# Two of a head's 64 table gathers as single-row transfers with byte offsets, shared by SyncE and ScalarE

**Profiler page.** How to read it: one execution, slowest core, us unless ns; L and a number is a source line. 1 busy time by engine, 2 the same in 40 slices (tenths; PEclk the granted TensorE clock), 3 DMA queues, 4 the chain that set the end, 5 groups by cost and what they waited for, 6 DMA issues and landing times.

```text
span 10267.9 us, 163257 instructions
## 1 busy us (share of the span) xinstructions
PE 7364.3 (72%) x29040; PEld 5620.2 (55%) x29040; DVE 5564.4 (54%) x23827; ACT 4097.5 (40%) x12195; POOL 7658.0 (75%) x8075
## 2 busy tenths in 40 slices
PE   6777767777677776767767677676776767777666
PEld 4555555555555555555555555555555555555544
DVE  5555555555555555555555555555555555555543
ACT  3433444344344443434444344443443444334323
POOL 3777777777777777777777777777777777777777
PEclk8888889888888888988888888898888888888888
DMA  2334333333333333343333333333333333333333
GB/s 77 107 107 114 107 113 108 107 113 107 113 108 108 112 107 114 108 113 107 107 113 108 114 107 107 114 108 113 107 107 113 108 113 107 107 114 108 108 107 102
DMA packets 447971, 1114.81 MB, mean 109 GB/s; under 512 B 146851, under 2 KB 180003, under 8 KB 446532
## 3 DMA queue, kind: packets, MB, share of 16 engines
q0 software_dynamic: 387120, 1057.61, 36.2%
q1 hardware_dynamic: 59796, 46.36, 1.6%
HBM read 1099.19 MB, written 4.19 MB: 107 GB/s over the span
## 4 chain that ended last, share of the span: by engine, by line
POOL 67%; issue 23%; PE 5%; DVE 3%; POOLq 1%; ACT 1%; DMA 0%; SPq 0%; DVEq 0%; ACTq 0%
POOL rows L309 67%; PE bank L455 2%; PE bank L468 0%; PE bank L395 0%; DMA rows<-table,row_i 0%; PE bank L385 0%; PE bank L397 0%; POOLq L306 0%; PE bank L366 0%; DVE pick L960 0%; DVE pick L963 0%; DVE row_f L966 0%; PE bank L427 0%; PE bank L437 0%; PE bank L471 0%
## 5 line engine op out<-in xcount | busy, mean ns | idle before, releaser
L309 POOL DMA_INDIRECT rows<-table,row_i x8065 | 7656.7, 949 | 2591.7 <-issue 2448.7
L455 PE MATMUL bank<-rows,diag 128*128 128x256 f32 x16384 | 4501.7, 440 | 1612.6 <-DMA rows<-table,row_i 1605.2
L455 PEld LDWEIGHTS bank<-rows,diag 128*128 128x128 f32 x16384 | 3655.7, 226 | 2425.4 <-issue 1616.3
L652 ACT ACTIVATE diag<-ident,wgt 128x128 f32<-128x128 f32 x8192 | 2441.3, 389 | 3.4 <-DVE wgt L981 3.4
L658 ACT ACTIVATE kv<-bank 128x256 f32<-128x256 f32 x512 | 195.6, 382 | 4451.7 <-PE bank L455 4451.7
L918 DVE MAX8 half<-bank 128x8 f32<-128x128 f32 x1024 | 255.8, 290 | 2007.7 <-PE bank L437 1994.5
L960 DVE TENSOR_TENSOR pick<-bank,pos 128x864 f32<-128x864 f32 x512 | 541.4, 1057 | 17.6
L963 DVE TENSOR_TENSOR pick<-pick,bank 128x864 f32<-128x864 f32 x512 | 539.4, 1054 | 17.7
L966 DVE TENSOR_REDUCE row_f<-pick 128x16 f32<-128x864 f32 x512 | 539.1, 1053 | 17.7
L468 PE MATMUL bank<-kT,qT 128*128 128x128 f32 (+3 forms) x1024 | 424.7, 500 | 172.3 <-DVE kT L999 172.3
L665 ACT ACTIVATE prob<-bank,nrow 128x128 f32<-128x128 f32 (+3 forms) x512 | 269.8, 527 | 648.5 <-DVE nrow L987 648.5
(11 more groups left out here) (132 smaller groups left out, 7944.5 us busy)
## 6 DMA issues: line engine op xcount, KB each, us to landing
rows<-table SPq DMA_DIRECT2D x16256, 1.0 KB
rows<-table,row_i POOLq DMA_INDIRECT x8065
adj_sb<-adjT SPq DMA_DIRECT2D x16, 1024.0 KB, 6.1
xb<-x_in SPq DMA_DIRECT2D x16, 256.0 KB, 6.6
out<-yb SPq DMA_DIRECT2D x15, 256.0 KB, 2.8
w_sb<-w SPq DMA_DIRECT2D x2, 1024.0 KB
rows<-wpkT SPq DMA_DIRECT2D x1, 512.0 KB
rows<-keysT SPq DMA_DIRECT2D x1, 512.0 KB
```

What stands on the lines that cost most here:

```text
L309: pool.indirect_dma_start(rows[:, GROUP * ring + k, :], None, table, bass.IndirectOffsetOnAxis(ap=row_i[:, par, t, GROUP * g + k:GROUP * g ...
L455: last = mm(kv_ps[:, 0:2 * D], diag[:, t % 2, k, :], rows[:, slot, :], start=(k == 0), stop=(k == TOPK - 1))
L652: last = A(diag[:, t % 2, k, :], ident[:, :], ACT.Copy, scale=wgt[:, par, t, k:k + 1])
```

**Old kernel.**

| what | value |
|---|---|
| time, median of 3 runs | 10268.94 us (10268.53 to 10269.13) |
| profiled execution, its own time | 10269.66 us |
| its span | 10267.9 us |
| granted TensorE clock, mean | 0.862 |
| GpSimd busy | 7658.0 us (75%) |
| TensorE matmuls busy | 7364.3 us (72%) |
| VectorE busy | 5564.4 us (54%) |
| ScalarE busy | 4097.5 us (40%) |
| chain that ended last | GpSimd 67%, issue 23%, TensorE 5%, VectorE 3% |

**Task.**

```python
HEADS = 8; NUM_KEYS = 128; NUM_KV = NUM_KEYS ** 2; FINAL_TOPK = 16
q = (x @ Wq).reshape(b, n, HEADS, DIM) * DIM ** (-0.5)
kv_scores, indices = _pk(x, Wq_pk, pk_keys)          # (16, 512, 8, 16): softmaxed weights and row numbers
offsets = jnp.arange(HEADS, dtype=indices.dtype) * NUM_KV
ind = indices + offsets[None, None, :, None]
k = jnp.einsum('bnhk,bnhkd->bnhd', kv_scores, keys_table[ind])
v = jnp.einsum('bnhk,bnhkd->bnhd', kv_scores, values_table[ind])
sim = jnp.einsum('bihd,bjhd->bhij', q, k)
attn = jax.nn.softmax(jnp.where(causal, sim, neg), axis=-1)
out = jnp.einsum('bhij,bjhd->bhid', attn, v)
return out.transpose(0, 2, 1, 3).reshape(b, n, HEADS * DIM) @ Wo
```

**Change tried.** A second slot, 14 of tile 1, is taken from GpSimd for each head but the first: 62 gathers a head instead of 63. The two slots' 256 rows are fetched as single-row transfers, in eight blocks of 32: six by SyncE (all of slot 14, half of slot 15), two by ScalarE, one ahead of the copy of tile 2's combined rows and one ahead of that of tile 3. VectorE scales the two columns of row numbers by 1024 and transposes them, so that the registers hold byte offsets, and source and target are addressed as bytes. Each slot has a semaphore of its own.

```diff
--- before.py
+++ after.py
@@ -8,6 +8,7 @@
 F32 = mybir.dt.float32
 I32 = mybir.dt.int32
 U32 = mybir.dt.uint32
+U8 = mybir.dt.uint8
 ALU = mybir.AluOpType
 ACT = mybir.ActivationFunctionType
 AX = mybir.AxisListType
@@ -34,9 +35,14 @@
 GROUP = 8
 GROUPS = TOPK // GROUP
 RING = NT * GROUPS
-SPT, SPK = 1, TOPK - 1
-SP_RING = GROUPS * SPT + SPK // GROUP
-SP_ROWS = 16 * P
+FAR_T, FAR_K, FAR = 1, TOPK - 2, 2
+FAR_SLOT = TOPK * FAR_T + FAR_K
+FAR_RING = FAR_SLOT // GROUP
+FAR_ROWS = 16 * P
+ROW_BYTES = 4 * 2 * D
+SP_SHARE = [(0, 0), (0, 32), (0, 64), (0, 96), (1, 0), (1, 32)]
+ACT_SHARE = [(1, 64), (1, 96)]
+ACT_BEFORE_COPY = [[], [], ACT_SHARE[:1], ACT_SHARE[1:]]
 HEADS = B * NH
 HX = D + 2
 
@@ -121,7 +127,8 @@
         pick = sb("pick", [P, TOPK, NC])
         row_f = sb("row_f", [P, TOPK])
         row_i = sb("row_i", [P, 2, NT, TOPK], U32)
-        sp_index = sb("sp_index", [P, 2, 2 * TOPK], U32)
+        far_row = sb("far_row", [P, 32], U32)
+        far_at = sb("far_at", [P, 2, 32], U32)
         wexp = sb("wexp", [P, 2, NT, TOPK])
         wsum = sb("wsum", [P, 2, NT])
         wrec = sb("wrec", [P, NT])
@@ -131,6 +138,8 @@
         prec = sb("prec", [P, NT])
 
 
+        rows_bytes = rows[:, :, :].bitcast(U8)
+        table_bytes = table.bitcast(U8).rearrange("r c -> (r c)")
         wpkT_sb = rows[0:DK, 0:8, :].rearrange("p a b -> p (a b)")
         keysT_sb = rows[0:DK, 8:16, :].rearrange("p a b -> p (a b)")
         wgT_sb = [rows[:, 16 + g, 0:D] for g in range(2)]
@@ -155,6 +164,7 @@
 
 
         turn_pool, turn_dve, turn_sp = sem("turn_pool"), sem("turn_dve"), sem("turn_sp")
+        turn_act = sem("turn_act")
         graph_weights_in, weights_in = sem("graph_weights_in"), sem("weights_in")
         made = sem("made")
         setup_mm, setup_cp = sem("setup_mm"), sem("setup_cp")
@@ -175,7 +185,9 @@
         sim_ready, sim_used = sem("sim_ready"), sem("sim_used")
         best_ready, wexp_ready, wgt_ready = sem("best_ready"), sem("wexp_ready"), sem("wgt_ready")
         row_ready = sem("row_ready")
-        sp_index_ready, sp_index_used, sp_row_in = sem("sp_index_ready"), sem("sp_index_used"), sem("sp_row_in")
+        far_at_ready = sem("far_at_ready")
+        sp_far_at_used, act_far_at_used = sem("sp_far_at_used"), sem("act_far_at_used")
+        far_row_in = [sem(f"far_row_in{i}") for i in range(FAR)]
         row_in = [sem(f"row_in{i}") for i in range(RING)]
         diag_ready, kv_group, kv_copied = sem("diag_ready"), sem("kv_group"), sem("kv_copied")
         kT_ready, kT_copied = sem("kT_ready"), sem("kT_copied")
@@ -222,8 +234,10 @@
         @block.sync
         def _(sp):
             sp.sem_inc(y_out, 1)
-            sp.sem_inc(sp_row_in, 1)
-            sp.sem_inc(sp_index_used, 3)
+            for i in range(FAR):
+                sp.sem_inc(far_row_in[i], 1)
+            sp.sem_inc(sp_far_at_used, 3)
+            sp.sem_inc(act_far_at_used, 3)
             sp.dma_start(xb[:, :, :], x_v[:, 0:NT, :]).then_inc(x_in, 16)
             for dst, src in graph_loads:
                 sp.dma_start(dst, src).then_inc(graph_weights_in, 16)
@@ -246,36 +260,34 @@
                 sp.sem_inc(turn_sp, 1)
                 sp.dma_start(out_v[:, ds(NT * b, NT), :], yb[:, :, :]).then_inc(y_out, 16)
 
-            def fetch_rows(H, par, quarters):
-
-                for q in quarters:
-                    if q == 0:
-                        sp.wait_ge(sp_index_ready, H + 1)
+            def fetch_rows(H, par, share):
+
+                for i, p0 in share:
+                    if (i, p0) == SP_SHARE[0]:
+                        sp.wait_ge(far_at_ready, H + 1)
                         sp.sem_inc(turn_sp, 1)
-                        sp.wait_ge(kv_group, GROUPS * (NT * H + SPT) + SPK // GROUP + 1)
+                        sp.wait_ge(kv_group, GROUPS * (NT * H + FAR_T) + FAR_K // GROUP + 1)
                         sp.sem_inc(turn_sp, 1)
-                    at = 32 * q + TOPK * SPT + SPK
-                    _, index = nc.values_load_multi_w_load_instructions(
-                        sp_index[at:at + 1, par, :], engines=[mybir.EngineType.SP], min_val=0,
-                        max_val=NH * NKV - 1,
+                    _, at = nc.values_load_multi_w_load_instructions(
+                        far_at[p0 + i:p0 + i + 1, par, :], engines=[mybir.EngineType.SP], min_val=0,
+                        max_val=(NH * NKV - 1) * ROW_BYTES,
                         skip_runtime_bounds_check_because="a row number is a head's offset plus two key numbers under 128")
-                    if q == 3:
-                        sp.sem_inc(sp_index_used, 1)
+                    if (i, p0) == SP_SHARE[-1]:
+                        sp.sem_inc(sp_far_at_used, 1)
                     for r in range(32):
-                        p = 32 * q + r
-                        sp.dma_start(rows[p:p + 1, TOPK * SPT + SPK, :], table[ds(index[r], 1), :])\
-                            .then_inc(sp_row_in, 16)
+                        sp.dma_start(rows_bytes[p0 + r:p0 + r + 1, FAR_SLOT + i, :],
+                                     table_bytes[ds(at[r], ROW_BYTES)].unsqueeze(0)).then_inc(far_row_in[i], 16)
 
             with sp.Fori(0, B - 1) as b:
                 load_adj(b + 1)
                 load_x(b + 1)
                 for h in range(NH):
-                    fetch_rows(NH * b + h + 1, (h + 1) % 2, (0, 1, 2))
+                    fetch_rows(NH * b + h + 1, (h + 1) % 2, SP_SHARE[:-1])
                     if h == NH - 1:
                         store_y(b)
-                    fetch_rows(NH * b + h + 1, (h + 1) % 2, (3,))
+                    fetch_rows(NH * b + h + 1, (h + 1) % 2, SP_SHARE[-1:])
             for h in range(NH - 1):
-                fetch_rows(NH * (B - 1) + h + 1, (h + 1) % 2, (0, 1, 2, 3))
+                fetch_rows(NH * (B - 1) + h + 1, (h + 1) % 2, SP_SHARE)
             for t in range(NT):
                 sp.wait_ge(y_used, B * NH + t + 1)
                 sp.dma_start(out_v[:, NT * (B - 1) + t, :], yb[:, t, :]).then_inc(y_out, 16)
@@ -305,7 +317,7 @@
 
                         pool.wait_ge(kv_group, GROUPS * (NT * H + t) + g + 1)
                         pool.sem_inc(turn_pool, 1)
-                        for k in range(GROUP - 1 if ring == SP_RING and not all_rows else GROUP):
+                        for k in range(GROUP - FAR if ring == FAR_RING and not all_rows else GROUP):
                             pool.indirect_dma_start(
                                 rows[:, GROUP * ring + k, :], None, table,
                                 bass.IndirectOffsetOnAxis(
@@ -446,12 +458,12 @@
                     if k % GROUP == 0:
                         pe.wait_ge(diag_ready, GROUPS * n + k // GROUP + 1)
                         ring = slot // GROUP
-                        if ring == SP_RING:
-                            pe.wait_ge(row_in[ring], 16 * (GROUP - 1) * (H + 1) + 16)
+                        if ring == FAR_RING:
+                            pe.wait_ge(row_in[ring], 16 * (GROUP - FAR) * (H + 1) + 16 * FAR)
                         else:
                             pe.wait_ge(row_in[ring], 16 * GROUP * (H + 1))
-                    if slot == TOPK * SPT + SPK:
-                        pe.wait_ge(sp_row_in, SP_ROWS * H + 1)
+                    if FAR_SLOT <= slot < FAR_SLOT + FAR:
+                        pe.wait_ge(far_row_in[slot - FAR_SLOT], FAR_ROWS * H + 1)
                     last = mm(kv_ps[:, 0:2 * D], diag[:, t % 2, k, :], rows[:, slot, :],
                               start=(k == 0), stop=(k == TOPK - 1))
                     if k % GROUP == GROUP - 1:
@@ -643,6 +655,24 @@
                 A(wexp[:, par, t, :], best[:, par, t, :], ACT.Exp, bias=nbest[:, par, t:t + 1],
                   accum_out=wsum[:, par, t:t + 1]).then_inc(wexp_ready, 1)
 
+            def fetch_rows(H, par, shares):
+
+                for i, p0 in shares:
+                    if (i, p0) == ACT_SHARE[0]:
+                        act.wait_ge(far_at_ready, H + 1)
+                        act.sem_inc(turn_act, 1)
+                        act.wait_ge(kv_group, GROUPS * (NT * H + FAR_T) + FAR_K // GROUP + 1)
+                        act.sem_inc(turn_act, 1)
+                    _, at = nc.values_load_multi_w_load_instructions(
+                        far_at[p0 + i:p0 + i + 1, par, :], engines=[mybir.EngineType.Activation], min_val=0,
+                        max_val=(NH * NKV - 1) * ROW_BYTES,
+                        skip_runtime_bounds_check_because="a row number is a head's offset plus two key numbers under 128")
+                    if (i, p0) == ACT_SHARE[-1]:
+                        act.sem_inc(act_far_at_used, 1)
+                    for r in range(32):
+                        act.dma_start(rows_bytes[p0 + r:p0 + r + 1, FAR_SLOT + i, :],
+                                      table_bytes[ds(at[r], ROW_BYTES)].unsqueeze(0)).then_inc(far_row_in[i], 16)
+
             def diagonals(H, par, t):
 
 
@@ -702,6 +732,8 @@
```

(17 more changed lines are left out.)

**Effect.** The kernel now needs 1.5% more time.

The changed kernel takes 10424.85 us (median of 4 runs, 10422.26 to 10437.4) against 10269.03 us for the kernel before, measured beside it: a ratio of 1.0153, 95% interval 1.0141 to 1.0166. It is slower by 1.5%. The mean granted clock of TensorE in the profiled execution is 0.826, where it was 0.862.

A forecast was written before the change was run, and what follows sets the result against it. The prediction took GpSimd's issue of row gathers to set the pace: 10269 us, less 159 us for gathers removed, plus 15 us for SyncE's late rows, gives 10125 us, range 10095 to 10450.

The forecast's parts named there:

- The gain from GpSimd: GpSimd's row gathers: one fewer in each of 127 heads takes 127 x 1.25 = 159 us off its path.
- The price of SyncE's rows: SyncE's single-row issue: byte offsets make row-number scaling unneeded, 0.40 us falls to 0.30 us a row, six blocks cost 74 us.
- The comparison with the period: SyncE's loop per head: 74 us of blocks plus perhaps 3 us landing and last matmuls just fits into 79 us.
- The term for late rows: TensorE in heads where SyncE's late rows hold it: 15 us added to the total.
- little of them should show: ScalarE's two blocks, about 12 us each, lie ahead of copies that now wait 35 us a head, so hardly cost time.
- The way to the other side: SyncE's issue: at 0.34 us a row or more, 85 us a head becomes the pace, about 10,900 us; slower overall 0.26.

**Why the forecast of a gain was wrong.**

**The main cause.** SyncE's issue of 192 single-row transfers replaced GpSimd as the pace, at 78.4 us a head against the 77.7 us that GpSimd's 62 gathers need, and an engine with no slack turned the end of each graph into lost time. With one of SyncE's six blocks of 32 rows not fetched, and all else as changed, the kernel took 10129.11 us, 160.7 us below the kernel before on that chip (10289.78 us), and SyncE stood at 0% of the chain that ended last. The whole change stood 148.9 us above the kernel before (10442.45 against 10293.57 us). In sum:

| step | us |
|---|---|
| one gather fewer a head, SyncE with five blocks (10129.11 - 10289.78) | -160.7 |
| from there to SyncE with six blocks, the store of y and the loads of the next graph ahead of its last two blocks, ScalarE's two blocks not fetched (10244.97 - 10293.57 = -48.6) | +112.1 |
| from there to the change as written (10442.45 - 10244.97) | +197.5 |
| the change | +148.9 |

The graphs' lengths, means over 14 graphs between stores of y, give the same steps: 623.4 us with five blocks, 630.5 us in the second step, 643.9 us in the change. 16 x 7.1 = 114 us and 15 x 13.4 = 201 us stand against the measured 112.1 and 197.5 us.

TensorE's granted clock fell too, from 0.862 on the mean to 0.826. It explains neither of the two steps up: in the kernel of the second step it was 0.834, nearly as low, and yet that kernel took 197.5 us less than the change, and its chain that ended last was 76% SyncE, 18% issue and 3% TensorE.

**The gain from GpSimd: right.** The forecast was 127 x 1.25 = 159 us if nothing else became the pace. It measured 160.7 us with SyncE relieved of one block.

**The price of SyncE's rows: nearly right.** The byte offset was to drop the fused register operation and bring a row from 0.40 to about 0.30 us, a block to 12.4 us. The operation did go, a row costs 0.32 us and a block 12.6 us, of which 2.1 us are the load of 32 registers. With SyncE's addresses alone changed, and 63 gathers kept, the time stayed at 10290.71 us (one run) against 10289.78 us, so the form costs nothing elsewhere. The trace before did hold the 37 ns and its gap; what it did not hold was which gaps would stay.

**The comparison with the period: wrong, and this is the step that failed first.** SyncE's 74 us and 3 us of landing and matmuls were held against "about 79 us" a head, and said to fit. The 79 came from the whole time divided by 128 heads, start and end included, less one gather. The period of the changed kernel, if GpSimd set it, is 62 x 1.2527 = 77.7 us. SyncE's 75.8 us, then 1.3 us of landing, 1.2 us of matmuls and the hand-over come to 78.4 us. The loop was longer than GpSimd's, not shorter.

The Trainium skill, "Perfetto Trace Analysis", section "What 'DMA-bound' means", counts among the limits the issuing engine's sequencer, seen as a track solid with transfers. The trace agrees: 766 row transfers follow each other from 5000.07 us for 310.5 us, broken only by the loads of registers and the hand-over of each head, and the queue has 59% of the chain. The Trainium skill's "DMA: Bandwidth & Descriptors", section "Issuing engines are not separate DMA queues", holds that issuing from several engines saves only the time to initiate, usually small beside the transfer. In the trace one row's issue, 0.32 us, is indeed less than its way to landing, 1.31 us for the last row of a head. But 192 issues follow each other in a head, so here the measurement decides: that time set the pace, and leaving out one of SyncE's six blocks took the kernel from 1.5% above the kernel before to 1.6% below it.

**The term for late rows, +15 us: wrong, and it turned the sign.** The forecast added 15 us for heads in which SyncE's late rows hold TensorE, an amount for which it gave no source, and it had no term for the end of a graph. In its place the runs showed +112.1 us from the longer loop and +197.5 us from the graphs' ends. At such an end the chain is serial. SyncE issues the store of y behind its fifth block, at 5310.95 us, though VectorE had finished y at 5291.8 us. VectorE waits 8.3 us for the store before it may move the new graph's x out. The load of the next x stands behind the sixth block, is issued at 5328.50 us and lands at 5336.7 us; VectorE waits 14.1 us for it. Only then come the normalising, the projections and the next row numbers, so SyncE's second fetch after the store starts at 5419.43 us, 90.1 us after the one before it (register load at 5329.3 us), not 78.4 us. The same chain, in order of time, in the kernel after:

```profile
5328.50 8.18 DMA xb<-x_in
5336.82 0.88 DVE stats L801 x4
...
5338.72 1.21 ACT diag L682 x5
...
5342.38 0.43 ACTq L673
...
5355.15 0.49 ACT xT L592
...
5419.43 2.03 SPq L271
```

VectorE's wait for the late x was 5.6 us in the kernel before, where SyncE still had about 14 us of slack a head. There a late number was caught up; a queue that is itself the pace does not get it back.

**ScalarE's blocks, "little of them should show": wrong here.** ScalarE's idle time before its copies was real, an average of 35 us a head. But at the graph's end a block stands on ScalarE ahead of the copy of the normalised tile's transpose (`ACTq L673` above, 5342.4 to 5352.9 us; the copy, `ACT xT L592`, at 5355.1 us), and delays the row numbers of which SyncE has none in reserve. Leaving out ScalarE's blocks brought a graph from 643.9 to 635.5 us and the kernel to 10314.97 us. Putting the store and the loads ahead of SyncE's last two blocks, and nothing else, brought a graph to 636.9 us and the kernel to 10331.15 us. Both together gave 10244.97 us. With SyncE one block shorter, the same ScalarE blocks cost nothing that shows: the gain was 160.7 us, where one gather fewer a head gives 159 us. Idle time on the mean did not say whether the work is on a chain in the one head that matters.

**The way to the other side** was named: SyncE's chain as the pace. It was put on a row costing 0.34 us or more and priced at 10,900 us. It came at 0.32 us a row and 10,425 us, since a loop only 0.7 us too long is enough to take all slack away. That the measured time lies under the range's upper end of 10,450 us is luck: the forecast had no path that led there.

The step of +112.1 us is more than the heads' difference, 127 x 0.7 = 89 us, and the traces show where the rest comes from. The 7.1 us a graph are 8 x 0.7 = 5.6 us for the heads and 3.3 - 1.8 = 1.5 us for the graph's end: with six blocks and both causes cleared a graph holds 3.3 us beyond 8 x 78.4 us, and with five blocks 1.8 us beyond 8 x 77.7 us. Most of the 3.3 us is the issue of the store and the two loads: the two blocks that carry them last 13.58 and 14.37 us from one load of registers to the next (5193.65, 5207.23, 5221.60 us), against 12.6 us for others.

What stays open: no complete kernel was run with both causes at the graphs' ends cleared, as the one of 10244.97 us leaves 64 of the 256 rows unfetched.

**What to carry to other kernels.**

Hold a candidate pace against the period that the other engines will have after the change, read from one steady loop of the trace, not against the total divided by the count; count landing, consumption and hand-over into the loop. When a change brings two loops within 1% of each other, as 77.7 and 78.4 us here, the slack that absorbed the events of once a graph is gone, so look for stores and loads that stand behind bulk work in the same queue, and for work put into a third engine's "idle" time, on the chain of that one event. Mean idle time hides both.

**What the runs showed of the hardware.**

SyncE issues one-row transfers back to back at 0.32 us each with a byte offset in a register and at 0.40 us with a row number, a fused 37 ns register operation and its gap being the difference. With byte offsets ScalarE does the same at the same rate (30 rows in 9.6 us), and neither was slowed by the other: SyncE's cycle was 78.4 us with ScalarE's blocks and 78.3 us without. Loading 32 registers from SBUF took 2.1 us in the middle. The kernel before took 10269 us beside the first measurement of the change, and 10290 and 10294 us on the two chips of the later ones; GpSimd's mean gather took 949 ns in the first and 952 ns in the kernel with the byte offsets alone. So each time here is set against the kernel before that was measured beside it.
